# The tail's residual tiles: nine loaded into the column buffer during the last scans, twelve between gate loads

**Profile.** The page is one execution under the profiler, slowest core; times in us unless marked ns, Lnnn a source line. Parts: engine busy times, 40 slices in busy tenths (PEclk is TensorE's granted clock), DMA queues, the critical chain, the costliest instruction groups (busy, mean ns, idle before and its releaser), DMA issues.

```text
span 3000.6 us, 48702 instructions
## 1 busy us (share of the span) xinstructions
PE 2769.8 (92%) x17480; PEld 1624.9 (54%) x17480; DVE 2776.4 (93%) x3280; ACT 1863.3 (62%) x3226; POOL 1195.1 (40%) x1157
## 2 busy tenths in 40 slices
PE   4887777999999999999999999999999999999868
PEld 2443333555555555555556555565555555565547
DVE  7549999999999999999999999999999999899985
ACT  5653536576666758566675857667575766767620
POOL 4324556343434435353444534354443632111100
PEclk9998888999999999999999999999999999999989
DMA  5977787989899998989989898989989899997756
GB/s 150 312 204 190 221 223 212 300 242 310 243 288 277 265 292 238 301 245 291 270 264 288 244 315 246 291 260 277 290 233 313 241 297 264 294 273 223 256 196 256
DMA packets 427952, 779.68 MB, mean 260 GB/s; under 512 B 42816, under 2 KB 282944, under 8 KB 427712
## 3 DMA queue, kind: packets, MB, share of 16 engines
q1 hardware_dynamic: 398832, 700.27, 80.7%
q10 hardware_dynamic: 28880, 76.30, 6.5%
HBM read 539.71 MB, written 236.72 MB: 259 GB/s over the span
## 4 chain that ended last, share of the span: by engine, by line
issue 46%; POOL 34%; PE 13%; DVE 4%; DMA 2%; ACT 1%; POOLq 0%; SPq 0%; ACTq 0%; DVEq 0%
POOL ln_x L902 11%; POOL lt L897 7%; POOL ln_x L904 6%; POOL lt L898 5%; PE ps_o L619 3%; PE ps_c L607 3%; POOL ln_gt L917 3%; PE ps_g L586 2%; PE ps_x L586 2%; POOL ln_ring L907 2%; PE ps_g L619 1%; DMA cb<-gate_scratch 1%; DVE hs L1055 1%; DVE hs L1074 1%; PE ps_x L580 1%
## 5 line engine op out<-in xcount | busy, mean ns | idle before, releaser
L607 PE MATMUL ps_c<-cb,wc 128*32 128x380 f32 (+1 forms) x9216 | 835.2, 499 | 22.6 <-ACT slot L733 15.9
L897 POOL TENSOR_SCALAR lt<-mv 128x3 f32<-128x3 f32 x192 | 208.2, 1085 | 1303.4 <-DVE mv L1037 1303.4
L586 PE MATMUL ps_x<-xt_x,w_in_sb 128*128 128x384 f32 x1616 | 572.9, 498 | 0.0
L619 PE MATMUL ps_o<-w_out_sb,sg 128*128 128x256 f32 x2016 | 539.3, 399 | 0.0
L607 PEld LDWEIGHTS ps_c<-cb,wc 128*32 128x32 f32 x9216 | 267.7, 111 | 476.0 <-issue 438.1
L586 PE MATMUL ps_g<-xt_g,w_in_sb 128*128 128x384 f32 x1344 | 478.4, 499 | 10.6 <-ACT xt_g L771 10.6
L619 PEld LDWEIGHTS ps_o<-w_out_sb,sg 128*128 128x128 f32 x2016 | 435.0, 256 | 72.4 <-issue 32.0
L586 PEld LDWEIGHTS ps_x<-xt_x,w_in_sb 128*128 128x128 f32 x1616 | 292.9, 190 | 270.6 <-issue 105.0
L710 ACT ACTIVATE xa<-xa,ln_x 128x256 f32<-128x256 f32 x606 | 319.4, 598 | 146.1 <-POOL ln_ring L907 146.1
L796 ACT ACTIVATE ps_g<-ps_g,more 128x384 f32<-128x384 f32 x336 | 172.3, 551 | 364.8 <-PE ps_g L586 364.8
L586 PEld LDWEIGHTS ps_g<-xt_g,w_in_sb 128*128 128x128 f32 x1344 | 241.5, 189 | 243.8 <-issue 94.0
(11 more groups left out here) (111 smaller groups left out, 3981.7 us busy)
## 6 DMA issues: line engine op xcount, KB each, us to landing
cb<-xin_scratch SPq DMA_DIRECT2D x768, 192.0 KB, 5.4
tab<-ratio_scratch SPq DMA_DIRECT2D x384, 384.0 KB, 5.6
xa<-in_x_dram SPq DMA_DIRECT2D x204, 384.0 KB, 5.0
xg<-in_x_dram SPq DMA_DIRECT2D x183, 384.0 KB, 6.3
xin_scratch<-xs SPq DMA_DIRECT2D x178, 384.0 KB, 5.8
out_dram<-xg ACTq DMA_DIRECT2D x169, 384.0 KB, 5.4
scan_scratch<-slot SPq DMA_DIRECT2D x84, 768.0 KB, 8.2
sg<-scan_scratch SPq DMA_DIRECT2D x168, 384.0 KB, 4.2
```

The costliest lines, as they stand in the source:

```text
L586: ins = pe.matmul(ps_t[:, j, 0:JOB], w_in_sb[:, k, first + j * P:first + (j + 1) * P], src[:, k, :], start=(k == 0), stop=(k == KH - 1))
L607: ins = pe.matmul(acc[b][WIDE * g:WIDE * (g + 1), :, lo:hi], wc[:, j, g, dw + 1, b, :], cb[e][:, g, :, lo + dw:hi + dw], start=(dw == 0), ...
L619: ins = pe.matmul(o, parts[k].rearrange("c (p i) -> c i p", i=TILES)[:, t, :], w_out_sb[:, k, :], start=False, stop=(k == KH - 1))
L897: pool.tensor_scalar(lt[:, 0, :], mv[:, :, 1], 1.0, LN_EPS, ALU.mult, ALU.add).then_inc(ln_step, 1)
```

**Old kernel.**

- median of 3 runs: 3007.69 us (3006.66 to 3008.27)
- profiled execution, its own time: 3002.36 us
- span of its trace: 3000.6 us
- PE busy: 2769.8 us (92%)
- DVE busy: 2776.4 us (93%)
- ACT busy: 1863.3 us (62%)
- POOL busy: 1195.1 us (40%)
- tab, gate and x loads: SyncE's queue, 384 KB each; a load of three x tiles is 1152 KB

**Computes.**

```python
h = (x - mu) * rsqrt(var + LN_EPS) * ln_g + ln_b          # layer norm over the channels
x_in, gate = split(h @ w_in + b_in); gate = sigmoid(gate)
u = silu(depthwise_conv3x3(x_in) + conv_b)
seq_row = u.reshape(B, L, D); seq_col = u.transpose(0, 2, 1, 3).reshape(B, L, D)
def scan(s):                                               # one direction
    r = cumsum(s * b / a_pow); return r * a_pow * c + s * d
def bid(s): return 0.5 * (scan(s) + flip(scan(flip(s))))
y = 0.5 * (bid(seq_row) + bid(seq_col) turned back)
return x + (y * gate) @ w_out + b_out
```

**Modification.** The places in the two buffers swap: tiles 3 to 11 lie in `u_col`, tiles 12 to 23 in `hs`. The three loads of tiles 3 to 11 are issued in step 10 of the last period, after the last read of `u_col` and after that step's load of the ratio table. In the tail gates 6 and 7 are issued first, and the four loads of tiles 12 to 23 stand ahead of the waits for gates 8, 10, 12 and 14.

```diff
--- before.py
+++ after.py
@@ -299,7 +299,7 @@
 
             if t < 3:
                 return (xg[0], xa[0], xa[1])[t][:, :, :].rearrange("p t d -> p (t d)")
-            big, i = (hs, t - 3) if t < 15 else (ucf, t - 15)
+            big, i = (ucf, t - 3) if t < 12 else (hs, t - 12)
             return big[:, i * TILES * D:(i + 1) * TILES * D]
 
         def tail_gate(b):
@@ -398,6 +398,13 @@
                     sp.dma_start(cb[e][shift * WIDE:(shift + 1) * WIDE, :, :, :].rearrange("p g m w -> p g (m w)"),
                                  xin_d[image][:, bass.ds(c * CM + first, CM), :]
                                  .rearrange("(g p) m w -> p g (m w)", p=WIDE)).then_inc(cb_loaded[e], 16)
+
+            def load_tiles(r):
+
+                big, i = (ucf, 3 * r) if r < 3 else (hs, 3 * (r - 3))
+                sp.dma_start(big[:, i * TILES * D:(i + 3) * TILES * D].rearrange("p (i d) -> p i d", d=D),
+                             x_t[TAIL + 3 * r + 3:TAIL + 3 * r + 6].rearrange("o p i d -> p o i d")
+                             ).then_inc(tail_loaded[r], 16)
 
             def load_gate(t):
 
@@ -536,6 +543,10 @@
                         store_sums(s + 1)
                     if scan:
                         load_tab(1)
+                    if n == UNITS - 1 and s == 10:
+                        sp.wait_ge(u_col_read, UNITS * PER_UNIT)
+                        for r in range(3):
+                            load_tiles(r)
                 if gate and static and n == 2:
                     load_xg(0, 0)
                 run_steps(step)
@@ -548,14 +559,12 @@
                 for t in (1, 2):
                     load_x(TAIL + t, t - 1)
                 sp.wait_ge(s_ready, UNITS)
-                for r in range(7):
-                    big, i = (hs, 3 * r) if r < 4 else (ucf, 3 * (r - 4))
-                    sp.dma_start(big[:, i * TILES * D:(i + 3) * TILES * D].rearrange("p (i d) -> p i d", d=D),
-                                 x_t[TAIL + 3 * r + 3:TAIL + 3 * r + 6].rearrange("o p i d -> p o i d")
-                                 ).then_inc(tail_loaded[r], 16)
-                    if r < 2:
-                        load_gate(6 + r)
+                load_gate(6)
+                load_gate(7)
+                later = {GATES: 3, GATES + 2: 4, GATES + 4: 5, GATES + 6: 6}
                 for t in range(GATES, JOBS - TAIL):
+                    if t in later:
+                        load_tiles(later[t])
                     sp.wait_ge(y_done, finished(TAIL + t - GATES))
                     load_gate(t)
 
```

**Forecast.** The prediction took TensorE as the tail's limit, a job every 3.11 us, broken by one stall at job 8's gate. Terms: -8.1 + 1 = -7.1 us; 3007.7 - 7.1 = 3000.6 us, range 2997.5 to 3005.0.

**Outcome.** The edit hardly moved the run time (-0.23%).

The changed kernel takes 3001.52 us (median of 16 runs), the kernel before, measured beside it, 3006.09 us (16 runs). The ratio is 0.9977, with an interval of 0.9969 to 0.9985: 6.9 us faster by the ratio (4.5 to 9.3). That is 0.23%, and the 0.2% of the stated chances lies inside the interval; the two medians alone are 4.6 us apart, at the lower end of it. The forecast was 3000.6 us within 2997.5 to 3005.0.

A forecast was written before the change was run, and what follows sets the result against it.

The forecast's parts named there:

- the stated chances: Whole kernel: faster by over 0.2% 0.66, within 0.2% 0.31, slower by over 0.2% 0.03.
- 8.1 us: Tail, job 8's gate: stall plus slower matmuls after TensorE's idle time cost 8.1 us, expected to go entirely.
- some 25: Tail: gate 8 asked for when job 0's gate is done, some 25 us before use, behind one load of tiles.
- the tiles were in the gates' way on one queue: Tail, SyncE's queue: gate 8's load stood behind 8 MB of x tiles, so its gate waited 6.57 us.
- some 1 us late (0.3 to 2): Last step of scans: sg lands at about 2904.5 to 2906, delaying VectorE's gating and the end some 1 us.
- 10.7: Last step of scans: three early loads, 3.54 MB at 415 GB/s, start about 2894.5 and end about 2903.
- the strongest way to a slower kernel: Last step of scans: tiles at half rate, sg near 2914, 10 us delay, about 3010 us; no separate chance given.

**Why the prediction held, and what it left out.**

**What made the kernel faster.** One stall in the tail is gone. Before, the gate of job 8 was asked for behind all seven loads of x tiles (8.3 MB) on SyncE's queue; VectorE waited 6.57 us for it, TensorE stood idle for 5.55 us and then ran its next job at the slower matmul rate (0.42 us in place of 0.27 for the bias matmul). From the timeline of the kernel before, the tile loads, the load of gate 8 (the first of four at 2921.74), and TensorE's stall:

```profile
2908.77 0.38 SPq L553 DMA_DIRECT2D hs<-in_x_dram  x1
...
2912.12 9.51 SPq L553 DMA_DIRECT2D u_col<-in_x_dram  x3
2921.74 10.47 SPq L407 DMA_DIRECT2D cb<-gate_scratch  x4
...
2944.15 0.39 PE L617 MATMUL ps_o<-bo,ones 128*128 128x256 bf16 x1 [5.55 <-DVE slot L1201]
...
2946.04 0.42 PE L617 MATMUL ps_o<-bo,ones 128*128 128x256 bf16 x1
```

The time from job 1's first matmul to the last residual was 80.08 us, and is 71.65 us with the change: 8.43 us less. The prediction had 8.1 us for this, because it counted the delay up to the start of job 9, and the first part of job 9 still ran slow. With the change, gate 8 was asked for 22.9 us before its use (the prediction had some 25), and the gates loaded into its buffer, `cb`, landed 4.3 to 11.4 us after their issue.

**It was order, not bytes.** The forecast said that the tiles were in the gates' way on one queue. Two runs set the order against the bytes. With all tile loads back in the tail but spread between the gate loads, that time was 71.65 us again and the ratio to the kernel before 0.9975, though the DMA engines ran full (415 and 413 GB/s) for 40 us. And in the kernel before, with one load of seven moved behind gate 8 and no byte taken out of the tail, the wait there fell from 6.57 to 2.96 us, and that time to 75.36 us. This kernel keeps the tiles' old places, so the gain doesn't hang on the swap of the two buffers. A third run shows that spreading isn't needed either: with three loads early and the other four in a block ahead of gate 8, the time was 71.66 us and the ratio 0.9978. Either half of the change removes the stall, so beside the spread loads the early ones gained nothing more in the tail. The Trainium skill, on its page "DMA: Bandwidth & Descriptors", section "Queues, rings and completion order", says that on each DMA engine the descriptors of a queue are consumed in the order of its ring; the trace agrees, gate 8 coming 3.6 us sooner for 1.18 MB less ahead of it.

**The cost of the early loads.** The forecast was that sg, the stored sums that the gating in the last step of scans reads, would land behind the three early loads, and gating begin some 1 us late (0.3 to 2), all of it on the way to the end. sg took 7.6 us to land in place of 3.5, VectorE waited 1.38 us, and gating began 13.39 us after the last table load in place of 11.90: 1.49 us late. With the early loads issued behind the load of sg, this went, and the time from the table load to the end fell from 98.39 to 96.85 us. So the delay did go to the end. The early loads themselves took longer than forecast: the last of them landed 12.3 us after the table load was issued, where the prediction had 10.7, and sg a microsecond behind it.

**The sum.** -8.43 + 1.49 = -6.9 us, where the forecast had -7.1 us; the ratio of 0.9977 is 6.9 us of 3006.09 us. That they agree to 0.2 us is in part luck: the interval runs from 4.5 to 9.3 us, the two medians alone are 4.6 us apart, and the forecast of 3000.6 us started from a median of three runs that lay 1.6 us above the later one. What the prediction named as the strongest way to a slower kernel, early loads at half of 415 GB/s that hold sg up by 10 us, did not come: the DMA engines moved 355 GB/s from 2896 to 2906 us, as these loads ran.

**What the prediction left out.** TensorE's clock in the last step of scans is a third term, and the prediction had none for it. From the gating with sg to job 1 the profiled execution before took 12.51 us, the changed one 9.53 us, with the granted clock at 0.83 before and 1.00 after from 2910 to 2920 us. That is 2.98 us in the changed kernel's favour in this trace. The runs don't tie it to the change: the kernel with the same early loads and the other four in a block took 12.50 us. The sum without it agrees with the timed ratio; with it, the traces differ by 9.9 us, just outside the ratio's 4.5 to 9.3 us. With one trace of each kernel, it stays open whether the change shifts this term at all.

**What to carry to other kernels.**

On a queue that serves in order, bulk loads that are needed late must not be issued in a block ahead of small loads that are needed soon; issue each bulk load between the small ones, so that what stands ahead of an urgent load can be moved within its lead. Full DMA engines are no stall by themselves: read how long before its use each load is asked for, and compare that with the time to landing. When loads are moved to an earlier place, look for the urgent load that they now stand ahead of, and put them behind it.

**What the runs showed of the hardware.**

TensorE's speed after a pause varied between executions. The stretch from the gating with sg to job 1 took 9.49 to 12.51 us in the six traces, a difference of 3.0 us, twice the 1.49 us that the early loads cost. Timeline of the changed kernel, the first two bias matmuls of the projection of the last scanned step:

```profile
2910.52 0.28 PE L626 MATMUL ps_o<-bo,ones 128*128 128x256 bf16 x1 [3.81 <-DVE sg L1131]
...
2911.55 0.27 PE L626 MATMUL ps_o<-bo,ones 128*128 128x256 bf16 x1
```

The same two matmuls in the timeline of the kernel that starts three loads early and issues the other four in a block:

```profile
2908.43 0.28 PE L628 MATMUL ps_o<-bo,ones 128*128 128x256 bf16 x1 [4.17 <-DVE sg L1133]
...
2909.46 0.42 PE L628 MATMUL ps_o<-bo,ones 128*128 128x256 bf16 x1
```

After 3.81 us of idle time the first kept its matmuls at 0.27 us, and its granted clock from 2910 to 2920 us was 1.00, the level of 2.4 GHz throughout; after 4.17 us the second fell to 0.42 us some 1 us later, and its clock in the same stretch was 0.69, in part at the level of 1.2 GHz. With the tile loads spread and none early, the pause was 2.38 us, that step ran fast, and the next job slow, so the stretch took 11.08 us. Before the change, the mean granted clock from 2940 to 2950 us, with most of the 5.55 us of idle time in it, was 0.67; with one load moved and pauses of 1.94 and 1.44 us in the same stretch, it was 1.00. What decides between the two levels here was not tried.

Issuing a load can itself take long: in the kernel before, SyncE needed 9.51 us to issue the last three loads of tiles, with four such loads and two gates (5.5 MB) issued in the 3.4 us ahead of them, against 1.64 us for the three early ones behind a single table load. That the queue had no more room is the likely reason; no run varied that alone.
